# New counts of constant products in the heads of a transformer's stages

**Profiler page.** One profiled execution on the slowest core, in us unless ns is written; L12 is line 12 of the kernel. 1 busy time (PEld: TensorE's weight loads), 2 busy tenths in 40 slices (PEclk: granted clock), 3 DMA queues, 4 the chain that ended last, 5 costly groups with the idle time before them and its releaser, 6 DMA issues. The chain is left out here.

```text
span 2838.2 us, 53504 instructions
## 1 busy us (share of the span) xinstructions
PE 2336.9 (82%) x20384; PEld 1819.3 (64%) x20384; DVE 1733.2 (61%) x3122; ACT 1096.2 (39%) x1760; POOL 569.6 (20%) x691
## 2 busy tenths in 40 slices
PE   0888879899989878999788888999888888986454
PEld 0666659755558757999755556888655566776332
DVE  6456555555655466877455554766466647766675
ACT  0344435344435444666333333344234331113433
POOL 2233331112211143322123322001022210002100
PEclk9999999899999998999899998999899989999766
DMA  2011100000000124656100000000000000001000
GB/s 81 37 67 67 67 34 23 12 5 7 11 13 36 64 75 141 220 209 218 62 16 30 30 15 11 6 6 8 12 15 14 14 10 3 4 1 47 1 0 30
DMA packets 40462, 121.98 MB, mean 43 GB/s; under 512 B 5800, under 2 KB 20799, under 8 KB 31872
## 3 DMA queue, kind: packets, MB, share of 16 engines
q1 hardware_dynamic: 31728, 76.19, 7.7%
q0 software_dynamic: 8592, 43.85, 4.5%
HBM read 90.91 MB, written 29.10 MB: 42 GB/s over the span
## 5 line engine op out<-in xcount | busy, mean ns | idle before, releaser
L602 DVE TENSOR_REDUCE b_top<-b_ps_unit 128x4 f32<-128x1024 f32 x128 | 156.7, 1224 | 212.7 <-PE b_ps_unit L720 212.7
L602 DVE TENSOR_REDUCE a_top<-a_ps_unit 128x4 f32<-128x1024 f32 x128 | 156.8, 1225 | 200.4 <-PE a_ps_unit L720 200.4
L515 ACT ACTIVATE b_probs<-b_ps_unit 128x1024 f32<-128x1024 f32 x128 | 131.3, 1026 | 360.4 <-PE b_ps_unit L742 360.4
L515 ACT ACTIVATE a_probs<-a_ps_unit 128x1024 f32<-128x1024 f32 x128 | 131.6, 1028 | 309.5 <-PE a_ps_unit L742 309.5
L738 PE MATMUL b_ps_unit<-b_qk 32*128 32x256 f32 x1024 | 93.3, 433 | 64.0 <-DVE b_top L602 46.7
L424 POOL TENSOR_TENSOR b_o_lo<-b_o_one,b_o_hi 128x256 fp32r<-128x256 f32 x64 | 46.7, 729 | 447.6 <-ACT b_o_hi L521 447.6
L738 PE MATMUL a_ps_unit<-a_qk 32*128 32x256 f32 x1024 | 91.8, 427 | 48.8 <-DVE a_top L602 35.0
L608 DVE RECIPROCAL b_o_one<-b_ps_out 128x256 f32<-128x256 f32 x64 | 111.9, 1748 | 11.4 <-PE b_ps_out L776 11.4
L608 DVE RECIPROCAL a_o_one<-a_ps_out 128x256 f32<-128x256 f32 x64 | 111.9, 1748 | 6.8 <-PE a_ps_out L776 5.7
L129 PE MATMUL experts_ps_h<-experts_x_t_hi,w_hi 128*128 128x256 f32 x368 | 108.1, 294 | 9.0 <-DVE experts_x_t_lo L2037 9.0
L424 POOL TENSOR_TENSOR a_o_lo<-a_o_one,a_o_hi 128x256 fp32r<-128x256 f32 x64 | 47.7, 746 | 337.3 <-ACT a_o_hi L521 337.3
(11 more groups left out here) (535 smaller groups left out, 7769.4 us busy)
## 6 DMA issues: line engine op xcount, KB each, us to landing
regions<-a_zero SPq DMA_DIRECT2D x16, 1024.0 KB, 5.3
late_w_raw_up<-w_up SPq DMA_DIRECT2D x7, 1028.0 KB, 6.3
late_w_raw_down<-w_down SPq DMA_DIRECT2D x7, 1024.0 KB, 5.0
results<-experts_y_out SPq DMA_DIRECT2D x23, 256.0 KB, 4.0
x<-x SPq DMA_DIRECT2D x2, 2048.0 KB, 8.6
raw<-w_f SPq DMA_DIRECT2D x32, 128.0 KB, 2.2
raw<-w_tree SPq DMA_DIRECT2D x16, 256.0 KB, 2.9
raw<-w_swiglu SPq DMA_DIRECT2D x16, 240.5 KB, 2.8
```

What stands on the lines that cost most here:

```text
L515: act.activation(probs[t][:, :, :], ps_unit[:, :, S:2 * S], ACT.Exp, scale=scale).then_inc(exped.sem, 1)
L602: dve.tensor_reduce(top[:, i, :].rearrange("p (j r) -> p j r", r=32)[:, :, 0], ps_unit[:, :, 0:S], AX.X, ALU.max).then_inc(maxed.sem, 1)
```

**Old kernel.**

| what | value |
|---|---|
| median of 3 runs | 2843.73 us |
| profiled execution, its own time | 2840.0 us |
| its span | 2838.2 us |
| mean granted TensorE clock | 0.933 |
| TensorE busy | 2336.9 us (82%) |
| VectorE busy | 1733.2 us (61%) |
| ScalarE busy | 1096.2 us (39%) |
| GpSimd busy | 569.6 us (20%) |

**Task.**

```python
x = x + L0_xattn(layernorm(x), ctx)   # masked self attention, feed-forward, cross attention, feed-forward (names a1, fa1, a2, fa2)
x = x + L0_ffn(layernorm(x))          # 8 experts, top 2 of a router's scores (router, experts)
x = x + L1_xattn(layernorm(x), ctx)   # 16 heads (b1)
x = x + L1_ffn(layernorm(x))          # 8 trees of depth 7 (tree)
x = x + L2_xattn(layernorm(x), ctx)   # 16 heads (b2)
x = x + L2_ffn(layernorm(x))          # gated experts and shared experts (swiglu)
x = x + L3_xattn(layernorm(x), ctx)   # one wide head (wide)
x = x + L3_ffn(layernorm(x))          # ternary weights, 8-bit activations (ternary)
return x
```

**Change tried.** The number of constant products is set anew in twelve calls of `warm`; in attention it now depends on the kind of stage (`kv` is "self" in a1, "norm" in a2 and "raw" in b1 and b2). Most counts fall; two rise, one in tree (20 to 32) and one in wide (12 to 19). Nothing else differs.

```diff
--- before.py
+++ after.py
@@ -666,7 +666,7 @@
         @block.tensor
         def _(pe):
             idle = ps_sent[:, 0, 0:P]
-            warm(pe, kit, idle, 38)
+            warm(pe, kit, idle, {"self": 20, "norm": 14}.get(kv, 28))
             pe.wait_ge(set_up.sem, set_up.at(0, 1))
             pe.wait_ge(set_up_v.sem, set_up_v.at(0, set_up_v.per))
 
@@ -824,7 +824,7 @@
                     weigh_0(b, m)
 
             flip(0)
-            warm(pe, kit, idle, 20 if affine else 9)
+            warm(pe, kit, idle, {"self": 20, "norm": 15}.get(kv, 9))
             project(0, 0)
             warm(pe, kit, idle, 5)
             project(0, 1)
@@ -1218,7 +1218,7 @@
                 last.then_inc(down.sem, 1)
 
             idle = ps_y[0][:, 0, 0:P]
-            warm(pe, kit, idle, 45)
+            warm(pe, kit, idle, 20)
             flip(0)
             warm(pe, kit, idle, 28)
             rise(0)
@@ -1713,7 +1713,7 @@
                 last.then_inc(owed.sem, 1)
 
             idle = ps_y[:, 0:P]
-            warm(pe, kit, idle, 45)
+            warm(pe, kit, idle, 42)
             pe.wait_ge(set_up.sem, set_up.at(0, 2))
             flip(0)
             warm(pe, kit, idle, 14)
@@ -2126,9 +2126,9 @@
             pe.matmul(ps_sum[:, 0:E], routing.ones[:, :], routing.before[:, NT, :], start=True, stop=True
                       ).then_inc(tallied.sem, 1)
             idle = ps_y[0][:, 0, 0:P]
-            warm(pe, kit, idle, 8)
+            warm(pe, kit, idle, 7)
             flip(0)
-            warm(pe, kit, idle, 18)
+            warm(pe, kit, idle, 11)
             rise(0, 0)
             rise(0, 1)
             for n in range(n_tiles):
@@ -2438,14 +2438,14 @@
                 last.then_inc(gathered.sem, 1)
 
             idle = ps_y[:, 0:P]
-            warm(pe, kit, idle, 32)
+            warm(pe, kit, idle, 14)
             flip(0)
-            warm(pe, kit, idle, 24)
+            warm(pe, kit, idle, 18)
             pe.wait_ge(row_moved.sem, row_moved.at(0, 1))
             logits(0, 0)
             logits(0, 1)
             flip(1)
-            warm(pe, kit, idle, 20)
+            warm(pe, kit, idle, 32)
             for t in range(NT):
                 more = t + 1 < NT
                 if more:
@@ -3079,9 +3079,9 @@
                 last.then_inc(weighed.sem, 1)
 
             idle = ps_o[1][:, 0, 0:P]
-            warm(pe, kit, idle, 32)
+            warm(pe, kit, idle, 30)
             flip(0)
-            warm(pe, kit, idle, 12)
+            warm(pe, kit, idle, 19)
             flip(1)
             project(0)
             for b in range(B):
```

**After the run.** The kernel now needs 0.69% less time.

The kernel after takes 2831.01 us, the median of 7 runs (2822.63 to 2835.42); the kernel before took 2844.7 us beside it (median of 7, 2835.3 to 2860.63). The ratio is 0.9931, 95% interval 0.9912 to 0.995: 0.69% or some 20 us by the ratio, 13.7 us by the medians. It is faster, by less than 1%.

The account below looks back on a forecast made before the run. Where the change acts, the kernel was taken to be bound by its own filler. Starts 26.7 us earlier, less 8.2 us given back at the low clock, take 18.5 us off 2843.7: 2825 us, range 2811 to 2842.

Parts of the forecast that it names:

- The lost time at the heads: Stage heads: filler outlasts the data, so shorter counts start the first real product earlier, 26.7 us in all.
- Router and wide: Heads of router and wide: first real product to start 0.3 us earlier in router and 0.2 us in wide.
- What the clock gives back: Six heads: clock comes up at the same moments, so earlier products run slow, losing 8.2 us; none in feed-forward heads.
- The total: Whole kernel: 26.7 - 8.2 = 18.5 us off 2843.7, predicted 2825 us; chance 0.83 for within 1%.
- The strongest way to the other side: Five heads: gaps behind shorter filler bring the clock up 10 us later, losing 22 us, about 2847 us; no separate chance.

**Why the prediction was right in its total, and where its terms missed.**

The main cause is this: the constant products (the filler) in the heads of the stages were themselves the last thing that the first real work waited for, and shorter filler let it start earlier. Two runs show it from either side. With 20 more constant products at six of the heads, which held the first transposes back by 4.3 us each and 25.6 us together, the kernel took 2878.97 us, 23.7 us more by the ratio of 1.0083 (interval 1.0051 to 1.0115). With no filler in any head it took 2824.48 us, 28 us less by the ratio of 0.9901, and less than the changed kernel itself (2832.63 us beside it). With the new counts in a1, fa1, a2, fa2, tree and swiglu alone the medians were 2835.72 against 2850.63 us, most of the way to the 2832.63 us of all the new counts, but the ratio of 0.9973 (0.9945 to 1.0001) does not tell that part from nothing.

**The lost time at the heads: right.** The prediction read from the trace of before how long the filler outlasted the data in each head, and from that that the first real product would come 26.2 us earlier over nine heads (a1 3.3, fa1 and fa2 3.5 each, a2 5.2, experts 1.1, b1 0, tree 3.3, b2 1.6, swiglu 4.7). Measured from the barrier (by the first VectorE row of the stage) in the first profile of either kernel it was 3.1, 3.4 and 3.4, 4.9, 1.5, 0, 3.7, 1.4 and 4.6, together 26.0 us. The 1.4 us of b2 depend on the profile: in a second one of the kernel before its first real product came at 6.85 us behind the barrier and not at 8.71, ahead of the 7.33 us after. The price of one constant product, 0.21 us at the low clock, was given as 9.84 / 45, which is 0.22; from start to start the 45 take 9.64 us, which is the 0.21.

**Router and wide: missed.** They were priced at 0.3 and 0.2 us gained; their 45 and 32 products had run at the full clock in the one profile that was read. After the change both heads ran at the low clock, and their first real product came 3.6 and 4.5 us later, not earlier. The low clock does not need the new counts: the kernel before, run again unchanged, had the low clock in both heads and a router stage of 137.84 us instead of 132.61; with the old count of router beside new ones elsewhere that stage took 138.11 us, and with the new counts of wide its head kept the full clock in one run. The step that failed is that one profile's clock at a head was taken for the clock of that head; of eight profiles of six kernels it was the only one with the full clock throughout router's head. At the low clock the counts overrun, old and new alike: router's 42 products last 7.68 us and the old 45 lasted 8.36, where the data is ready after 4.7 us. In wide the new counts carry a cost of their own, as the 7 more products behind its first transposes hold its second ones: against the repeated profile of before, at the low clock too, its first real product came 1.1 to 1.7 us later.

**What the clock gives back: right for a2, wrong in the other terms.** It was priced at 8.2 us, because the clock was expected to come up at the same moments and the earlier work to run slow until then. The moments did not stay: over two profiles each, the full clock came 19.2 and 18.6 us behind the start of a1 before and 15.2 and 15.7 after, in a2 16.3 and 16.6 before (559.2 in the first trace, not near 558.4 as the prediction had it) and 14.7 and 12.6 after, in tree 14.9 and 17.1 before and 14.5 and 13.9 after; only in swiglu is there no such shift (13.2 and 11.7 before, 11.9 and 13.5 after). By the mean of two profiles each, a2's stage became 2.3 us shorter out of 4.9 gained at its head (2.9 expected). a1 kept 4.1 us of 3.1 and experts 2.3 of 1.5, where 1.5 and 0.5 were to be given back. The feed-forward stages were said to give nothing back; they kept 1.7 us in fa1 and 2.9 in fa2 out of 3.4 each, and the clock came up 14 to 17 us behind the barrier, behind the first real product at 12.3, where it had been up before it. Tree kept 3.8 us of 3.7 and swiglu 5.0 of 4.6, so no loss is seen in these two where 1.5 and 1.7 had been forecast, though the two lengths of swiglu after differ by 4.3 us. b2 should have been 0.9 us shorter and was 5.2 longer. Three profiles with the new 28 products at its start show 316.4, 317.9 and 318.2 us, four with the old 38 show 310.8 to 315.9, one with none 314.6. The length follows the granted clock of the stage, 0.95 to 0.96 in the three, 0.97 to 0.99 in the four and 0.97 in the one. Whether the shorter filler or the moment of its barrier brings the lower clock stays open, since it also differs between executions of one count.

**The total: right.** 26.7 - 8.2 = 18.5 us was forecast, ratio 0.9935. Measured were 0.9931 and, run once more, 0.9937. Part of that agreement is luck, a balance of misses: router, wide and b2 came out worse than forecast, a1, experts, tree and swiglu better. With router and wide counted in, the first real products came 17.9 us earlier by the first two profiles, and 23.2 us earlier against the repeated profile of before, where 26.7 had been forecast; the loss to the clock was smaller than forecast in a1, experts, tree and swiglu, and larger in fa1, fa2 and b2. The two profiles of the kernel before span only 8.5 us more on average than the two after: both were faster than the median of their kernel (2840.0 and 2843.3 us against 2844.7 and 2845.5), and the first one after was slower than its own (2835.42 against 2831.01).

**The strongest way to the other side: did not happen.** It was feared that gaps behind a shorter filler would make the clock come up 10 us later in five heads. With no filler at all, and TensorE waiting 6.5 and 4.1 us in fa1's head, the clock came up 15 us behind the barrier, no later than with the shorter filler and 3 us later than in the two profiles before; with 20 more products it stayed low for 25 us, with TensorE never idle.

The Trainium skill, in "TensorE: Matmul & The Clock Gate", Part 1, says that "the default state is throttled, and activity releases the throttle". The traces agree in that the clock falls around the barriers and comes up again under real work. For the filler they agree only in part: in fa1's head, with TensorE 5.00 us busy out of every 5.00 from 5 us behind the barrier on, the clock came up ahead of the first real product in both profiles of the kernel before, after 12 us, but in another run with the same counts there it stood at 0.50 for 21.5 us, and with 20 more products for 25 us. Activity of this kind did not release the throttle reliably, and the measurement decides. Why these products sometimes raise the clock and sometimes don't is not shown.

**What to carry to other kernels.**

Filler that is meant to hold the clock is an instruction stream like any other: look in the trace whether it or the data ended last ahead of the first real product, and then run the kernel without any of it, which here was 0.3% faster than the carefully counted version. A count is a time only at one clock; where the clock of a stretch differs between executions, the same count overruns at the low one, so take the clock from several profiles and not from one. A change of some 20 us spread over twelve stages is seen sooner in the first real product of each head than in stage lengths: between two profiles of the kernel before, the first repeated within 0.05 us in eight of eleven heads, while stage lengths moved by up to 5 us. Where the clock differs in the head itself, the first real product moves too (4.3 us in router, and 1.5 us in fa1 in a run with its old counts).

**What was not expected of the hardware.**

- Constant products in the heads did not bring the full clock sooner reliably. In fa1 it came up 12 us behind the barrier in two profiles with 45 + 28 products (45 ahead of the first transposes, 28 behind them), 21.5 us in a third with the same counts, 25 us with 65 + 28, and 15 us with none.
- One program has different clocks in the same head: router's 45 products took 5.21 us in one execution and 8.36 us in another.
- The clock around one head moves a stage by some microseconds: in two profiles of one program router took 132.6 us with the full clock in its head and 137.8 us with the low one.
